# A decoder layer's mixture of experts: tokens sorted by expert on the chip, 15 blocks of 256 rows

### Which function is being tuned?

```python
x = layernorm(x + attn(x, x, causal), ln1)
x = layernorm(x + attn(x, encoder_output), ln2)
# mixture of experts over xf = x.reshape(1024, 128)
topw, topi = top_k(softmax(xf @ rw + rb), 2)
topw = softmax(topw)
combine = zeros((1024, 8)).at[arange(1024)[:, None], topi].add(topw)
h = gelu(einsum('td,edf->etf', xf, w1) + b1[:, None, :])     # exact gelu
eo = einsum('etf,efd->etd', h, w2) + b2[:, None, :]
x = layernorm(x + einsum('etd,te->td', eo, combine), ln3)
```

### Which lines change?

The dense expert stage is replaced by a sorted one. For each token the two experts are found, the token's place among its expert's tokens is counted by matmuls with a triangle and a matrix of ones, and POOL writes the token's row (with its number beside it) into the DRAM tensor `slots`, once for each of its two experts, by indirect DMA. `slots` was filled with blank rows during the attention (4.5 MB). The experts then work on 15 blocks of 256 rows: 8 fixed ones (the first 256 rows of each expert) and 7 that are chosen by the counts, whose rows and weights POOL fetches by indirect DMA; POOL also splits those weights. Each block's result is transposed, and POOL writes its rows by token number into the DRAM tensor `mixes` (two indirect DMAs a block). At the end `mixes` is read back, and TensorE sums input and both results with diagonal matrices of the gates. The weights come in one array `w12`, w1 and w2 side by side, laid out by the host without arithmetic.

```diff
+    BLK = 2 * P
+    ROW = D + 4
+    DYN = (2 * TOKENS - E) // BLK + 1 + E - 1 - E        # 7
+    slots = nc.dram_tensor("slots", [E * TOKENS + BLK, ROW], F32, kind="Internal").ap()
+    mixes = nc.dram_tensor("mixes", [2 * TOKENS, D], F32, kind="Internal").ap()
...
+        ORDER = [("s", 0), ("s", 1), ("s", 2), ("s", 3), ("d", 0), ("s", 4), ("d", 1), ("s", 5), ("d", 2), ("d", 3),
+                 ("s", 6), ("d", 4), ("d", 5), ("s", 7), ("d", 6)]
...
 @block.sync
+            sp.wait_ge(scattered, 16 * 2 * TILES)
+            sp.wait_ge(scores_ready, UNITS)
+            for e in range(E):
+                sp.dma_start(xg[:, e, :], slot_pairs[e * PAIRS:e * PAIRS + P, :]).then_inc(x_in[e], 16)
+            for i in range(2):
+                sp.wait_ge(out_sent[i], 32 * len(range(i, BLOCKS, 2)))
+            for g in range(2):
+                for k in range(2):
+                    first = k * TOKENS + g * TPC * P
+                    sp.dma_start(mix_sb[:, k, g * TPC:(g + 1) * TPC, :],
+                                 mixes[first:first + TPC * P, :].rearrange("(t p) d -> p t d", p=P)).then_inc(mix_in[g], 16)
...
 @block.scalar
+                if t == 2:
+                    act.wait_ge(blank_ready, 1)
+                    act.dma_start(slots.rearrange("(g p j) c -> p g (j c)", p=P, j=2),
+                                  blank[:].unsqueeze(1).broadcast_to((P, (E * TOKENS + BLK) // BLK, 2 * ROW))).then_inc(prefilled, 16)
...
+            for n in range(BLOCKS):
+                gelu(n, 0)             # 128x256 each, from PSUM
+                gelu(n, 1)
+                h_leading(n, 0)        # 128x512
+                gelu(n, 2)
+                x_leading(n + 1)       # 128x256
+                gelu(n, 3)
+                h_leading(n, 1)
...
 @block.tensor
+            def ranks(b):
...
+                for t in BATCHES[b]:
+                    o = probsT_ps[:, 1, RANKS + t * E:RANKS + (t + 1) * E]
+                    for earlier in range(t):
+                        nc.tensor.matmul(o, ones_bf[:], either[:, earlier, :], start=(earlier == 0), stop=False)
+                    mm = nc.tensor.matmul(o, tri_bf[:], either[:, t, :], start=(t == 0), stop=True)
+                mm.then_inc(ranks_ready, 1)
...
+            for n in range(BLOCKS + 2):
+                if n < BLOCKS:
+                    up(n)                  # 12 matmuls of 256 columns
+                    x_transpose(n + 1)     # 2 transposes
+                if 1 <= n <= BLOCKS:
+                    down(n - 1)            # 12 matmuls of 256 columns
+                if n >= 2:
+                    out_transpose(n - 2)   # 2 transposes
+            pe.wait_ge(gelu_ready, FC * BLOCKS)
+            pe.wait_ge(diag_ready, 2 * TILES)
+            for g in range(2):
+                pe.wait_ge(mix_in[g], 32)
+                total(g, 0)                # ident x y2 + diag x mix, 12 matmuls
...
 @block.vector
+            router_picks(0)
+            router_rows(0)
+            router_logits(1)
+            router_shift(1)
+            router_picks(1)
+            router_rows(1)
+            router_gates()
+            block_table()
+            gate_values()
+            dve.wait_ge(gates_ready, 1)
+            x_rest(0)
+            for n in range(BLOCKS + 2):
+                if n < BLOCKS:
+                    h_rest(n, 0)           # 128x512
+                    x_rest(n + 1)          # 128x256
+                if 1 <= n <= BLOCKS:
+                    out_bias(n - 1)        # 128x256
+                if n >= 2:
+                    out_copy(n - 2)        # 128x256
+                if n < BLOCKS:
+                    h_rest(n, 1)
+                diagonal(n)
+            centered = []
+            for g in range(2):
+                moments(g)
+                centered.append(center(g))
+                if g == 1:
+                    finish(0, centered[0])
+            finish(1, centered[1])
...
 @block.gpsimd
+            def scatter_rows(b):
+                pool.wait_ge(pos_ready, b + 1)
+                pool.wait_ge(y2_copied, BATCHES[b][-1] + 1)
+                pool.wait_ge(prefilled, 16)
+                for t in BATCHES[b]:
+                    for k in range(2):
+                        pool.indirect_dma_start(slots[:, :], bass.IndirectOffsetOnAxis(pos[:, t, k:k + 1], 0),
+                                                y2[:, t, k, :], None).then_inc(scattered, 16)
+            def fetch_weights(i):
...
+                if i >= 2:
+                    pool.wait_ge(wdyn_ready, i - 1)
+                pool.indirect_dma_start(w_raw[:, i % 2, :], None, w12[:, :],
+                                        bass.IndirectOffsetOnAxis(wrow_i[:, i:i + 1], 0)).then_inc(w_raw_in[i], 16)
+            def fetch_slots(i):
+                pool.indirect_dma_start(xg[:, E + i, :], None, slot_pairs[:, :],
+                                        bass.IndirectOffsetOnAxis(row_i[:, i:i + 1], 0)).then_inc(x_in[E + i], 16)
+            def split_weights(i):
+                pool.wait_ge(w_raw_in[i], 16)
+                if i >= 3:
+                    pool.wait_ge(down_ready, DYN_AT[i - 3] + 1)
+                hi, lo = wdyn[:, i % 3, 0:2 * FF], wdyn[:, i % 3, 2 * FF:4 * FF]
+                nc.gpsimd.tensor_copy(hi, w_raw[:, i % 2, :]).then_inc(wdyn_hi_ready, 1)
+                pool.wait_ge(wdyn_hi_ready, i + 1)
+                nc.gpsimd.tensor_tensor(lo, w_raw[:, i % 2, :], hi.bitcast(F32), ALU.subtract).then_inc(wdyn_ready, 1)
+                fetch_weights(i + 2)
+            def scatter_block(n):
+                pool.wait_ge(o_tok_ready, n + 1)
+                for j in range(2):
+                    pool.indirect_dma_start(mixes[:, :], bass.IndirectOffsetOnAxis(
+                        xg_i[:, fetched(n), j * ROW + D:j * ROW + D + 1], 0), o_tok[:, n % 2, j * P:(j + 1) * P], None,
+                        bounds_check=NEVER - 1, oob_is_err=False).then_inc(out_sent[n % 2], 16)
+            scatter_rows(0)
+            scatter_rows(1)
+            pool.wait_ge(table_ready, 1)
+            pool.wait_ge(scattered, 16 * 2 * TILES)
+            for i in range(2):
+                fetch_weights(i)
             for e in range(TPC, E):
                 w2_remainder(e)
+            for i in range(DYN):
+                fetch_slots(i)
+            for n in range(BLOCKS):
+                for i in range(DYN):
+                    if DYN_AT[i] - 4 == n:
+                        split_weights(i)
+                scatter_block(n)
```

More of the change, by code:

```diff
@@ L19, with build_decoder_layer @@
 MASKED = -1e30
[L22 removed]
+def build_decoder_layer(nc, x, ctx, sa, ca, ln, router_w, router_b, w12, b1, b2, out):
     NSEQ = x.shape[0]
@@ L100, in build_decoder_layer, with number @@
         neg_half = sb("neg_half", [P, TILES])
-        rank = sb("rank", [P, E])
+        tri_bf = sb("tri_bf", [P, P], BF16)
+        ones_bf = sb("ones_bf", [P, P], BF16)
+        numbers = {"expert": E, "first_row": E, "first_weight": E, "limit": 3, "ordinal": DYN, "pair": E * 3, "lane": 1}
+        numbers_i = sb("numbers_i", [P, sum(numbers.values())], I32)
+        numbers_f = sb("numbers_f", [P, sum(numbers.values())])
+        def number(tile, name):
+            first = sum(n for k, n in list(numbers.items())[:list(numbers).index(name)])
+            return tile[:, first:first + numbers[name]]
         raw_sb = sb("raw_sb", [D, 2, FF])
@@ L105, in build_decoder_layer @@
         w1_lo = sb("w1_lo", [D, E, FF], F32R)
-        y2T_hi = sb("y2T_hi", [P, TILES * P], F32R)
-        y2T_lo = sb("y2T_lo", [P, TILES * P], F32R)
+        y2 = sb("y2", [P, TILES, 2, ROW])
+        blank = sb("blank", [P, 2 * ROW])
         qT = sb("qT", [P, 2, P])
@@ L124, in build_decoder_layer @@
         yT = sb("yT", [P, 2, TILES * P])
-        r_one = sb("r_one", [P, 8, TILES])
-        gate = sb("gate", [P, TILES, E])
-        gate_parts = sb("gate_parts", [P, TILES, 2, E], F32R)
+        lg, ex, mx, rows = (sb(n, [P, TILES, E]) for n in ("lg", "ex", "mx", "rows"))
+        ix = sb("ix", [P, TILES, E], U32)
+        ixf = sb("ixf", [P, TILES, 2])
+        pick, sel = sb("pick", [P, TILES, 2, E]), sb("sel", [P, TILES, 2, E])
+        either = sb("either", [P, TILES, E], BF16)
+        posf, pos = sb("posf", [P, TILES, 2]), sb("pos", [P, TILES, 2], I32)
+        lmax = sb("lmax", [P, TILES])
+        r_one = sb("r_one", [P, 6, TILES])
+        gates = sb("gates", [P, 2, TILES])
+        flags, running, ones_f = (sb(n, [P, E * 3]) for n in ("flags", "running", "ones_f"))
+        match, tmp = sb("match", [P, DYN, E * 3]), sb("tmp", [P, DYN, E * 3])
+        owner = sb("owner", [P, DYN, E])
+        rowf, wrowf = sb("rowf", [P, DYN]), sb("wrowf", [P, DYN])
+        row_i, wrow_i = sb("row_i", [P, DYN], I32), sb("wrow_i", [P, DYN], I32)
+        dyn_tmp = sb("dyn_tmp", [P, DYN, FC, E])
+        dyn_b1, dyn_b2 = sb("dyn_b1", [P, DYN, FC]), sb("dyn_b2", [P, DYN])
         early = ExitStack()
```

(166 more changed lines are left out.)

516 lines of the change are left out of this document (225 added, 291 removed).

### What does the profiler show before the change?

The page is one execution under the profiler, slowest core; times in us unless marked ns, Lnnn a source line. Parts: engine busy times, 40 slices in busy tenths (PEclk is TensorE's granted clock), DMA queues, the critical chain, the costliest instruction groups (busy, mean ns, idle before and its releaser), DMA issues.

```text
span 217.9 us, 4776 instructions
## 1 busy us (share of the span) xinstructions
PE 200.0 (92%) x1723; PEld 133.0 (61%) x1723; DVE 167.5 (77%) x327; ACT 150.7 (69%) x267; POOL 82.5 (38%) x116
## 2 busy tenths in 40 slices
PE   3999999999999999986668999999999999999980
PEld 2345564655656555654546777777777778777760
DVE  5695977768999988895379688988566988766685
ACT  3345475655675656649786899998988788888910
POOL 7999167696577335667241021220000020000002
PEclk9999999999999999999799999999999999999997
DMA  3671123123123100111100000000000001000001
GB/s 86 192 177 22 25 59 134 23 61 115 27 63 105 51 3 0 51 48 53 48 0 0 5 0 0 3 0 0 0 0 5 2 0 48 0 3 0 0 0 48
DMA packets 13175, 7.93 MB, mean 36 GB/s; under 512 B 2489, under 2 KB 11745, under 8 KB 13153
## 3 DMA queue, kind: packets, MB, share of 16 engines
q1 hardware_dynamic: 13152, 7.64, 13.1%
HBM read 6.32 MB, written 0.52 MB: 31 GB/s over the span
## 4 chain that ended last, share of the span: by engine, by line
PE 85%; issue 4%; DVE 3%; ACT 3%; DMA 1%; POOL 1%; SPq 1%; DVEq 0%; POOLq 0%
PE probsT_ps L778 22%; PE scores_ps L614 15%; PE scores_ps L757 6%; PE scores_ps L758 6%; PE scores_ps L759 6%; PE probsT_ps L706 6%; PE scores_ps L669 4%; PE scores_ps L676 3%; PE act_ps L573 3%; PE dve_ps L628 2%; PE scores_ps L612 2%; PE scores_ps L545 2%; PE dve_ps L793 2%; PE act_ps L793 2%; PE scores_ps L555 1%
## 5 line engine op out<-in xcount | busy, mean ns | idle before, releaser
L1027 DVE TENSOR_TENSOR h_lo<-probs,h_hi 128x512 fp32r<-128x512 f32 x64 | 43.5, 691 | 21.0 <-ACT h_hi L470 20.8
L478 ACT ACTIVATE probs<-scores_ps,bias_cols 128x512 f32<-128x512 f32 x64 | 44.4, 706 | 10.7 <-PE scores_ps L759 10.5
L470 ACT CAST h_hi<-probs 128x512 fp32r<-128x512 f32 x64 | 40.7, 639 | 0.0
L614 PE MATMUL scores_ps<-spread,qT 128*64 128x512 f32 x128 | 35.8, 638 | 0.0
L757 PE MATMUL scores_ps<-y2T_hi,w_hi 128*128 128x512 f32 x64 | 26.4, 412 | 1.2 <-DVE mixedT L950 1.2
L778 PE MATMUL probsT_ps<-h_hi,w_hi 128*128 128x512 f32 (+1 forms) x68 | 27.4, 402 | 0.0
L1259 POOL TENSOR_TENSOR rstd<-ve,neg_half 128x2 f32<-128x2 f32 (+1 forms) x3 | 2.8, 936 | 63.9 <-DVE ve L1070 63.9
L778 PE MATMUL probsT_ps<-h_lo,w_hi 128*128 128x512 f32 (+1 forms) x68 | 25.9, 380 | 0.0
L778 PE MATMUL probsT_ps<-h_hi,w_lo 128*128 128x512 f32 (+1 forms) x68 | 25.8, 379 | 0.0
L758 PE MATMUL scores_ps<-y2T_lo,w_hi 128*128 128x512 f32 x64 | 25.6, 399 | 0.0
L759 PE MATMUL scores_ps<-y2T_hi,w_lo 128*128 128x512 f32 x64 | 25.3, 396 | 0.0
(11 more groups left out here) (145 smaller groups left out, 373.6 us busy)
## 6 DMA issues: line engine op xcount, KB each, us to landing
raw_sb<-in_L_xattn_e_w SPq DMA_DIRECT2D x8, 256.0 KB, 3.9
x_sb<-in_L_xattn_e_w SPq DMA_DIRECT2D x8, 256.0 KB, 2.8
spread<-keysT SPq DMA_DIRECT2D x48, 16.0 KB
ctx_sb<-in_ctx SPq DMA_DIRECT2D x2, 256.0 KB, 5.1
x_sb<-in_x SPq DMA_DIRECT2D x1, 256.0 KB, 3.0
out<-x_sb SPq DMA_DIRECT2D x1, 256.0 KB, 2.3
out<-x_sb SPq DMA_DIRECT2D x2, 128.0 KB, 1.8
x_sb<-in_x SPq DMA_DIRECT2D x1, 192.0 KB, 2.6
```

The costliest lines, as they stand in the source:

```text
L470: nc.scalar.copy(h_hi[:, n % (2 * FC), :], h_raw[:, n % 4, :]).then_inc(h_hi_ready, 1)
L478: nc.scalar.activation(h_raw[:, n % 4, :], up_bank(n), ACT.Gelu, bias=bias_cols[:, i:i + 1]).then_inc(gelu_ready, 1)
L614: mm = nc.tensor.matmul(o[b * SEQ:(b + 1) * SEQ, :], qT[:, slot, b * SEQ:(b + 1) * SEQ], keys_bd[:, s % 2, half * HP:(half + 1) * HP, 2 * ...
L1027: nc.vector.tensor_tensor(h_lo[:, slot, :], h_raw[:, n % 4, :], h_hi[:, slot, :].bitcast(F32), ALU.subtract).then_inc(h_lo_ready, 1)
```

### How fast was the old version?

| | before |
|---|---|
| median of 3 runs | 220.46 us (219.29 to 221.68) |
| profiled execution | 219.61 us, span 217.9 us |
| TensorE busy | 200.0 us (92%) |
| VectorE busy | 167.5 us (77%) |
| ScalarE busy | 150.7 us (69%) |
| POOL busy | 82.5 us (38%) |
| bytes by DMA | 7.93 MB |

### Faster or slower?

New time over old: 1.155, so slower.

The changed kernel takes 254.03 us (253.06 to 256.18), the kernel before 220.06 us on the same chip: the ratio is 1.155, 95% interval 1.145 to 1.165. It is slower by 34 us. The profiled execution has a span of 251.3 us, against 217.9.

The account below looks back on a forecast made before the run. The prediction took POOL, not TensorE, to bound the experts' stage: 105 us of POOL work from 112 us on, to about 216 us, then a 17 us tail, given as 232 us, between 212 and 253.

Parts of the forecast that it names:

- 35 us saved on blocks: Experts' stage: 15 blocks take some 62 us on TensorE and ScalarE, 35 less than the dense stage's 97 us.
- new serial parts: Around the blocks: router's second half, ranks, positions and sixteen transfers put first input at 137 us; afterwards a 17 us tail.
- The start: Ahead of the experts: POOL's stream of indirect transfers, splits and remainders was taken to begin at 112 us.
- a few us more: Attention: writing the 4.5 MB of blank rows may cost it this much.
- The transfers: POOL's queue: 60 indirect transfers at 1.2 us each, 72 us.
- The lower bound: POOL's indirect issue: bounded by POOL's smallest operation, 0.59 us, and a plain transfer's landing, 1.8 us; 1.2 us taken.
- The splits: POOL's queue: seven weight splits of about 3.7 us, from a half as wide subtraction of 1.28 us; 26 us.
- the remainders: POOL's queue: four remainders, 5 us.
- the wait for the rows: POOL's queue: a wait for the landed rows, counted within its 105 us, no size of its own given.
- The tail: Kernel's end: last rows go out, `mixes` comes back, sum, norm and store follow; 17 us in place of 7.
- a block at 4.1 us: Experts' stage: ScalarE's gelus and casts about 3.7 us, 4.1 with hand-overs, against TensorE's 3.09 us plus four transposes.
- The other side: POOL's issues: at no more than 0.6 us, POOL keeps up and the kernel ends about 211 us; chance of faster 0.19.

### Why was the prediction right on the side and too low?

**The main cause.** The sorted kernel took 254.0 us where the dense one took 220.1, because the work that sorting needs is one serial stream on POOL. Between 117.3 and 231.2 us POOL issued 60 indirect transfers (0.97 us and a gap of 0.30 undisturbed, 80 us in all), split seven blocks' weights at 3.7 us of work each, and made four remainders of 1.28 us: 112 of 114 us, and 2.2 more went in waiting for the token rows to land. TensorE began five of the seven fetched blocks 0.1 us after POOL had split their weights. The prediction forecast this: POOL and not TensorE would bound the experts. When the fetched blocks used weights that were in SBUF already, so that the splits and weight fetches fell away, the kernel took 223.7 us, 30 less. When the block results left by plain transfers on another queue, it took 236.2 us, 18 less. With both it took 220.2 us, 34 less, the whole loss.

**Why it is no gain even then.** The prediction said that 35 us saved on blocks would be set against new serial parts ahead and behind. With the fetched blocks on weights already in SBUF the parts are, from the trace: 27.5 us from the last unit's transpose (114.2) to the first `up` (141.7), 59.7 us of blocks, and 20.4 us from the last result transfer to the end; before, 0.3, 97.1 and 7.1. So 37 us are won and 40 paid. The sort is router, ranks, sixteen transfers of 1.27 us, their landing and the read back; the tail is landing, a read of `mixes` of 3.2 us, sums, norm and store.

**What the sum missed.** The mechanism held; the sizes in the sum failed. In the trace's time, the prediction put POOL's stream from 112 to 216 us and the end at 232; measured are 117.3, 231.2 and 251.3 us. Its own terms, 105 us of stream from 112 and 17 of tail, add up to 234 and not 232. The other 17 us lie in these terms:

- The start, 5 us. This is the step that failed by being put at nothing: the prediction named the 4.5 MB of blank rows as "a few us more" for the attention and left them out of the sum. While they went out, SyncE's small transfers that spread the keys slowed down, one round's exponential came 8.0 us late, and the last one 7.3 us. With the fill issued ten rounds later the kernel took 247.4 us, 6.6 less, and POOL's stream began at 108.6 us, ahead of the 112 that had been taken.
- The transfers, 8 us, the term that was mis-sized most: 80 us with their gaps, 1.34 us each on average, where 1.2 us each, 72 in all, had been taken between two bounds. (The lower bound, 0.59 us, was not POOL's shortest operation; a 128x128 cast took 0.29. It did no harm.) The splits (26 us), the remainders (5) and the wait for the rows (2) came out as put.
- The tail, 3 us: 20 from the end of POOL's stream, where 17 had been taken. The sums of `mixes` and input begin at half clock: the matmuls of the sum took 0.21 us each before 239.9 us and 0.11 after.

A slip stands behind them: the sum was made in time of the trace, where the kernel before ends at 217.9 us, and was given as measured time, where it took 220.5. The changed kernel has the same 2.7 us between its span of 251.3 and its median of 254.0. The time came out 1 us above the range (253 at the top), so any one of the three terms, or this slip, put right would by this sum have left it inside.

**What was off without harm.** The prediction put a block at 4.1 us, with ScalarE the slowest, and 15 blocks at 62 us. With POOL out of the loop a block takes 3.3 us and TensorE is the slowest, full over 40 us, while ScalarE was busy 37 of them; a half-width gelu took 0.47 us, as the 0.5 that was taken. That the whole stage, 59.7 us with the weights in SBUF, is still near the 62 is luck: the first blocks ran slower, at a granted clock of 0.77, and the last results left one behind the other. As POOL set the pace in the changed kernel, none of this showed there.

**What was not seen.** POOL's computing also holds up VectorE. In the changed kernel VectorE's steps for the hidden units' remainders and the gates' diagonals took 40.4 us, and 25.2 without the splits. With plain result transfers, where POOL's queue had room, the kernel took 236.2 us with the splits and 220.2 without them and their fetches: 16 us, and VectorE spent 18 us more on those steps. The two sizes agree; no run takes one without the other. In the changed kernel itself the queue comes first: TensorE waited 12.3 us right behind splits and 5.3 for the input's remainder from VectorE.

**The other side.** That cheap issues, 0.6 us, would bring the kernel to 211 us did not come about: an issue with its gap took 1.27 us, twice as much. The best measured form, with the fetched blocks on weights already in SBUF and the late fill, reached 217.2 us.

**What stays open.** In the runs without splits the fetched blocks use weights chosen beforehand, not by counts; whether the splits can be moved to ScalarE and VectorE, which have room, cheaply enough to keep the 3 us won at 217.2, was not tried. How much of the 30 us that go with the splits is their place in POOL's queue, and how much VectorE's waits beside them, was not separated.

### What carries over to other kernels?

Count a sorted or gathered form by the instructions of the queue that must issue its transfers, not by the matrix work that it saves: here 60 issues of 1.27 us or more, seven splits and four remainders filled 114 us of POOL, where the dense experts had taken 97 us. Add the parts that can't overlap, the sort ahead and the way back behind, as terms of their own: they cost 40 us where 37 could be won. Look whether an engine that is given more work shares something with another: here POOL's splits made a 0.27 us step of VectorE last 2.4. And a large transfer that is not urgent belongs where no small one is waited for; moving the same 4.5 MB ten rounds down gave back 6.6 us.

### What did the runs show of the hardware?

An indirect transfer of 128 rows held POOL for about 0.95 us, when it followed another, whether a row had 528 bytes (token rows), 1,056 (slots) or 4,096 (weights), with 0.30 us to the next; behind a split the weight fetches held it for 1.13 to 1.16 us. The medians to landing were 2.3, 2.8 and 4.6 us:

```profile
135.62 0.96 POOL L1397 DMA_INDIRECT slots<-y,pos  x1 [0.30 <-issue]
...
141.30 0.95 POOL L1406 DMA_INDIRECT w_raw<-in_L_xattn_e_w,wrow_i  x1 [0.30 <-issue]
...
148.95 0.95 POOL L1411 DMA_INDIRECT xg_all<-slots,row_i  x1 [0.30 <-issue]
```

VectorE and POOL got in each other's way only in part. While POOL subtracted or cast, VectorE's steps whose inputs lie all in SBUF (the hidden units' remainders, the gates' diagonals) were held until POOL's step was over, and took up to 2.4 us in place of 0.69 and 0.27; steps that read PSUM kept their time (the input's remainder 0.41 us, the copy of the results 0.41). POOL's indirect transfers did not do this: with 30 of them and no splits a hidden units' remainder took 0.69 us on average, as in the kernel before.

The idle sort also costs clock. In the changed kernel TensorE was busy 1.2 of the 22 us from 118 to 140 us, at a granted clock of 0.50 (1.2 GHz), and the first blocks ran at 0.67 on average:

```profile
118.00:140.00 22.00, 1.23 (x34) 1.06 (x34) 8.41 (x43) 1.11 (x3) 15.28 (x16) 0.50 0.15 49
143.00:160.00 17.00, 14.43 (x83) 13.79 (x83) 9.28 (x14) 11.44 (x25) 14.93 (x13) 0.67 0.43 145
```

That the engine starts slow behind idleness and is released by activity stands in the Trainium skill, "TensorE: Matmul & The Clock Gate", Part 1; the trace agrees, with the first matmul of 256 columns of an `up` at 0.58 us at 143.0 us and at 0.39 us at 158.3 us.
